# Gated linear attention and product-key experts: sums over d in four column groups, values spread as four-byte numbers

### Which function is being tuned?

```python
q, k = silu(x @ Wq), silu(x @ Wk);  v = x @ Wv;  f = sigmoid(x @ Wf1 @ Wf2)
def step(S, qkvf):                       # S: 16 heads x 16 (d) x 16 (dv)
    S = ft[..., :, None] * S + kt[..., :, None] * vt[..., None, :]
    ot = einsum('bhk,bhkv->bhv', qt, S)  # the sum over d
og = rmsnorm(o * sigmoid(x @ Wg1 @ Wg2)) * norm_weight
x = x + og @ Wo
# experts: product keys pick 8 of 4096 experts per head, rows of down_embed and up_embed
h = softmax(scores) * gelu(x . down_embed[indices]);  out = sum of h * up_embed[indices]
```

### What does the change do?

The split into three parts and its stacking are gone; the spread takes v in four bytes over all 128 partitions. The sums over d are taken four units at a time, each into 32 columns of the array and its own 32 partitions of `o_ps`, and the rows of Wo, norm_weight and Wg2 are permuted to suit. In the fold the maximum of `down` is taken in two halves at the end of the attention, the constant row's matmuls and its three parts come earlier, and half of the low parts of `up` are made at the start of the experts.

```diff
-LAG = 6
+FOUR = 4
+NBATCH = UNITS // FOUR
...
-        sel = sb("sel", [3 * QUAD, 4, P], bf16)
-        red = sb("red", [P, D, P])
+        sel = sb("sel", [P, D, P])
+        red = sb("red", [P, FOUR, QUAD])
...
-            def third_part(n, g):
...
-                    nc.scalar.activation(v_f[:, g, :], bank[:], ACT.Copy, scale=w_scl[:, 4:5])
-                    nc.scalar.activation(v_p[:, 0, g, :], bank[:], ACT.Copy, scale=w_scl[:, 4:5]).then_inc(s_ppfree, 1)
+                    evac(n, b, 2 + g, v_f[b][:, g, :], ACT.Copy, w_scl[:, 4:5])
...
-            def head_rest(n, b, g):
-
-                dve.wait_ge(s_ppfree, n * PP_STEPS + 3 + g)
-                nc.vector.scalar_tensor_tensor(v_r[:, g, :], pp[(b * PP_STEPS + 2 + g) % 2][:], w_scl[:, 4:5], v_p[:, 0, g, :],
-                                               ALU.mult, ALU.subtract).then_inc(s_vr, 1)
...
+            dve.wait_ge(s_down, 16)
+            down_magnitude(0)
             both(tail_ogn, n)
+            down_magnitude(1)
             both(tail_x1, n)
...
-                    if step in (4, 5) and 0 in halves:
-
-                        pe.wait_ge(s_vr, n * EG + step - 3)
...
-                nc.tensor.matmul(vb[(u - aways(u)) % 2][:], sel[:, u % 4, :], v_s[b][:, u % D // 4, u // D, :], start=True,
+                nc.tensor.matmul(vb[(u - aways(u)) % 2][:], sel[:, u % D, :], v_f[b][:, u // D, :], start=True,
                                  stop=True).then_inc(s_vb, 1)
...
-            def reduce(n, u):
-                pe.wait_ge(s_prod, n * UNITS + u + 1)
-                if u % D == 0 and not (none_before(n) and u == 0):
-
-                    pe.wait_ge(s_og, n * EG + u // D)
-                nc.tensor.matmul(o_ps[:], red[:, u % D, :], prod[:, u % NPROD, :],
-                                 start=u % D == 0, stop=u % D == D - 1).then_inc(s_red, 1)
+            def reduce(n, k):
+
+                pe.wait_ge(s_prod, n * UNITS + FOUR * k + FOUR)
+                if k % FOUR == 0 and not (none_before(n) and k == 0):
+
+                    pe.wait_ge(s_og, n * EG + k // FOUR)
+                for j in range(FOUR):
+                    last = nc.tensor.matmul(o_ps[QUAD * j:QUAD * (j + 1), :], red[:, k % FOUR, :],
+                                            prod[:, (FOUR * k + j) % NPROD, :], start=k % FOUR == 0, stop=k % FOUR == FOUR - 1)
+                last.then_inc(s_red, 1)
...
                     if not away(u):
                         spread(n, b, u)
-                    if u >= LAG:
-                        reduce(n, u - LAG)
-                    elif tail:
-                        reduce(n - 1, UNITS - LAG + u)
+                    if u % FOUR == 0:
+                        if u >= NPROD:
+                            reduce(n, u // FOUR - 2)
+                        elif tail:
+                            reduce(n - 1, NBATCH - 2 + u // FOUR)
...
-            magnitude(stage[:].rearrange("p a b -> p (a b)"))
+            magnitude(down_mx[:])
             scale(0, 0).then_inc(s_ds, 1)
...
-            up_low(1)
-            up_low(2)
             dve.wait_ge(s_mh, 1)
             nc.vector.scalar_tensor_tensor(m_w[:, 1], mf[:], scl[:, 2:3], m_w[:, 0], ALU.mult, ALU.subtract)
-            up_low(3)
...
+            up_low(1)
+            dve.wait_ge(s_uh, NUP)
...
             places(2)
+            for j in range(2, 4):
+                ls = slice(j * ELO // 4, (j + 1) * ELO // 4)
+                last = nc.vector.scalar_tensor_tensor(up_s[:, 1, ls], stage[:, ls], scl[:, 4:5], up_s[:, 0, ls],
+                                                      ALU.mult, ALU.subtract)
+            last.then_inc(s_ul, 1)
             normal(2)
```

More of the change, by code:

```diff
@@ L72, in attention @@
 def attention(nc, x, wq, wk, wv, wo, wf1, wf2, wg1, wg2, norm_w, c_ident, c_sel, c_red, c_bm, down, x1_dram, x2t_dram, v_dram,
-              cacc, ident, stage):
+              cacc, ident, stage, down_mx):
     x_v = x.rearrange("b (ts p) e -> b p ts e", p=P)
@@ L93, in sem @@
             return ctx.enter_context(nc.semaphore(name))
-        sel_f = sb("sel_f", [3 * QUAD, 4 * P])
-        sel = sb("sel", [3 * QUAD, 4, P], bf16)
-        red = sb("red", [P, D, P])
+        sel = sb("sel", [P, D, P])
+        red = sb("red", [P, FOUR, QUAD])
         bm = sb("bm", [P, P])
@@ L131, in attention @@
         g_s = [sb(f"g_s{b}", [P, EG, TILE]) for b in range(BATCH)]
[L132 to L135, removed]
+        v_f = [sb(f"v_f{b}", [P, EG, TILE]) for b in range(BATCH)]
         kv = sb("kv", [P, 2, TILE])
@@ L175, in attention @@
         s_ppfree = sem("s_ppfree")
-        s_vsplit = sem("s_vsplit")
-        s_vs = sem("s_vs")
         s_vb = sem("s_vb")
@@ L210, in attention @@
         s_ws = sem("s_ws")
-        s_vr = sem("s_vr")
-        s_v2 = sem("s_v2")
         s_xl = sem("s_xl")
         CARRIES = UNITS // 4
-        STACKED = 12 * 16
         WLOADS = 13
@@ L247, in _ @@
         def _(sp):
-            for dst, src in ((ident[:], c_ident), (sel_f[:], c_sel), (red[:].rearrange("p a b -> p (a b)"), c_red),
+            for dst, src in ((ident[:], c_ident), (sel[:].rearrange("p a b -> p (a b)"), c_sel), (red[:].rearrange("p a b -> p (a b)"), c_red),
                              (bm[:], c_bm)):
@@ L277, in store @@
                 sp.dma_start(x1_v[b, :, bass.ts(it, SUB), :], x1[:]).then_inc(s_x1st, 16)
[L279 to L288, removed]
             def put_values(n, b):
-                sp.wait_ge(s_vr, (n + 1) * EG)
-                sp.dma_start(v_dram[b].rearrange("g p t -> p g t"), v_f[:]).then_inc(s_vst, 16)
+                sp.wait_ge(s_ppfree, n * PP_STEPS + 2 + EG)
+                sp.dma_start(v_dram[b].rearrange("g p t -> p g t"), v_f[b][:]).then_inc(s_vst, 16)
             def spread_values(n, b, a):
@@ L308, in _ @@
             put_values(0, 0)
-            stack(0, 0)
             for a in range(NVD):
@@ L322, in during @@
                         load_res(n, it, b)
-                    if u == 23 and head:
-                        stack(n + 1, 1 - b)
                     if u == 30 and tail:
@@ L388, in heavy @@
                     if u >= NPROD or not none_before(n):
-                        pool.wait_ge(s_red, n * UNITS + u - NPROD + 1)
+                        pool.wait_ge(s_red, n * NBATCH + (u - NPROD) // FOUR + 1)
                     nc.gpsimd.tensor_tensor(prod[:, u % NPROD, :], state[:, u % NS, :], q_s[b][:, u // D, :],
@@ L395, in heavy @@
                         head_rstd(n + 1)
-                    if head and u in (18, 19):
-                        third_part(n + 1, u - 18)
                     if tail and u == 20:
@@ L401, in _ @@
             head_rstd(0)
-            for g in range(EG):
-                third_part(0, g)
             def body(it, first, last):
@@ L485, in values @@
                 if not none_before(n):
-                    act.wait_ge(s_vsplit, n)
-                    act.wait_ge(s_vs, n * STACKED)
                     act.wait_ge(s_vst, n * 16)
+                if not (isinstance(n, int) and n < 2):
+                    act.wait_ge(s_vb, (n - 1) * NK)
                 for g in range(EG):
-                    act.wait_ge(s_ppfull, n * PP_STEPS + 3 + g)
-                    bank = pp[(b * PP_STEPS + 2 + g) % 2]
-                    nc.scalar.activation(v_f[:, g, :], bank[:], ACT.Copy, scale=w_scl[:, 4:5])
-                    nc.scalar.activation(v_p[:, 0, g, :], bank[:], ACT.Copy, scale=w_scl[:, 4:5]).then_inc(s_ppfree, 1)
+                    evac(n, b, 2 + g, v_f[b][:, g, :], ACT.Copy, w_scl[:, 4:5])
             def thin(n, b):
                 evac(n, b, 4, low[:], ACT.Copy, w_scl[0:48, 5:6])
[L499 to L503, removed]
             def query(n, b, g):
@@ L558, in during @@
                 if head:
-                    second_part(n + 1)
                     thin(n + 1, 1 - b)
@@ L591, in _ @@
             query(0, 0, 0)
-            second_part(0)
             query(0, 0, 1)
@@ L614, in _ @@
             dve.wait_ge(s_wload, 16 * WLOADS)
-            nc.vector.tensor_copy(sel[:].rearrange("p a b -> p (a b)"), sel_f[:])
             for c in range(EG):
@@ L656, in head_low @@
                                                ALU.mult, ALU.subtract).then_inc(s_xl, 1)
-            def head_rest(n, b, g):
-                dve.wait_ge(s_ppfree, n * PP_STEPS + 3 + g)
-                nc.vector.scalar_tensor_tensor(v_r[:, g, :], pp[(b * PP_STEPS + 2 + g) % 2][:], w_scl[:, 4:5], v_p[:, 0, g, :],
-                                               ALU.mult, ALU.subtract).then_inc(s_vr, 1)
             def tail_gate(n, b, g):
-                dve.wait_ge(s_red, n * UNITS + (g + 1) * D)
+                dve.wait_ge(s_red, n * NBATCH + (g + 1) * D // FOUR)
                 dve.wait_ge(s_ppfree, n * PP_STEPS + PP_STEPS)
@@ L750, in heavy @@
                         head_low(n + 1, 1 - b, u - 5)
-                    if head and u in (11, 13):
-                        head_rest(n + 1, 1 - b, (u - 11) // 2)
```

(88 more changed lines are left out.)

### What does the profiler show before the change?

How to read it: one execution, slowest core, us unless ns; L and a number is a source line. 1 busy time by engine, 2 the same in 40 slices (tenths; PEclk the granted TensorE clock), 3 DMA queues, 4 the chain that set the end, 5 groups by cost and what they waited for, 6 DMA issues and landing times.

```text
span 3098.0 us, 104713 instructions
## 1 busy us (share of the span) xinstructions
PE 2845.7 (92%) x39235; PEld 2073.5 (67%) x39235; DVE 2741.4 (88%) x8174; ACT 1882.7 (61%) x3575; POOL 1889.2 (61%) x2194
## 2 busy tenths in 40 slices
PE   5899888899888855699999999999999999999999
PEld 2344444444443334588888888888888888888888
DVE  4989999888999846799999999999999999999996
ACT  5455555545555331577776777677777767776764
POOL 3999898988889810355555555555555555555554
PEclk8999999989999886899999999999999999999999
DMA  4233333333333230000000000000000000000000
GB/s 154 87 108 111 99 93 96 107 92 105 99 100 92 72 111 16 15 16 23 23 18 21 23 23 16 23 23 18 21 23 23 18 21 23 23 18 21 23 15 16
DMA packets 118541, 157.28 MB, mean 51 GB/s; under 512 B 15168, under 2 KB 82656, under 8 KB 117568
## 3 DMA queue, kind: packets, MB, share of 16 engines
q1 hardware_dynamic: 118208, 152.10, 16.1%
HBM read 105.92 MB, written 33.55 MB: 45 GB/s over the span
## 4 chain that ended last, share of the span: by engine, by line
PE 56%; DVE 2%; issue 1%; ACT 0%; DVEq 0%; POOL 0%; POOLq 0%
PE ps_h L1709 7%; PE ps_a L1723 7%; PE ps_o L1734 7%; PE ps_o L1736 7%; PE ps_o L1735 7%; PE ps_h L1711 7%; PE ps_h L1710 7%; PE ps_s L1688 5%; PE ps_s L1685 1%; DVE stage L1860 0%; DVE uh L1847 0%; DVE i L1789 0%; DVEq L1851 0%; DVE vl L1850 0%; PE ps_s L1697 0%
## 5 line engine op out<-in xcount | busy, mean ns | idle before, releaser
L1513 POOL TENSOR_TENSOR gp<-stage,gp 128x512 f16<-128x512 f32 x512 | 593.5, 1159 | 863.3 <-DVE uh L1847 498.5
L1709 PE MATMUL ps_h<-ext,down_t 128*128 128x128 f16 x4096 | 718.6, 220 | 11.0 <-ACT stage L1603 11.0
L1710 PE MATMUL ps_h<-ext,down_t 128*128 128x128 f16 x4096 | 717.2, 220 | 0.0
L1711 PE MATMUL ps_h<-ext,down_t 128*128 128x128 f16 x4096 | 717.1, 220 | 0.0
L390 POOL TENSOR_TENSOR prod<-state,q_s 128x512 f32<-128x512 f32 x512 | 642.4, 1268 | 107.8 <-DVE state L726 106.6
L1603 ACT ACTIVATE stage<-ps_h,scl 128x512 f32<-128x512 f32 x512 | 350.1, 684 | 456.8 <-PE ps_h L1711 450.4
L884 PE MATMUL o_ps<-prod,red 128*128 128x512 f32 x1024 | 537.9, 616 | 49.0 <-DVE og L667 46.7
L1734 PE MATMUL ps_o<-up_s,gp 128*128 128x256 f16 x2048 | 558.6, 273 | 8.5 <-POOL gp L1513 5.1
L1736 PE MATMUL ps_o<-up_s,gp 128*128 128x256 f16 x2048 | 558.7, 273 | 0.0
L1735 PE MATMUL ps_o<-up_s,gp 128*128 128x256 f16 x2048 | 558.6, 273 | 0.0
L1709 PEld LDWEIGHTS ps_h<-ext,down_t 128*128 128x128 f16 x4096 | 402.4, 98 | 46.1 <-ACT stage L1603 11.1
(11 more groups left out here) (227 smaller groups left out, 5511.3 us busy)
## 6 DMA issues: line engine op xcount, KB each, us to landing
v_d<-v_dram SPq DMA_DIRECT2D x192, 256.0 KB
v_s<-v_p SPq DMA_DIRECT2D x192, 64.0 KB, 2.0
x_in<-in_L_attn_x SPq DMA_DIRECT2D x16, 512.0 KB, 4.1
v_dram<-v_f SPq DMA_DIRECT2D x16, 512.0 KB, 3.1
x_res<-in_L_attn_x SPq DMA_DIRECT2D x16, 512.0 KB, 6.1
x2t_dram<-x2t SPq DMA_DIRECT2D x16, 512.0 KB, 3.0
x_dram<-x SPq DMA_DIRECT2D x16, 512.0 KB, 4.2
exs<-x2t_dram SPq DMA_DIRECT2D x64, 128.0 KB, 2.2
```

The lines of the kernel that those rows point to most:

```text
L1513: nc.gpsimd.tensor_tensor(gp[i][:, 1, :, ts], gh[i][:, j], gp[i][:, 0, :, ts], ALU.subtract).then_inc(s_gl, 1)
L1709: nc.tensor.matmul(out_k, down_t[:, 0, c, l, :], xt[i][:, 0, c, :], start=c == 0, stop=False)
L1710: nc.tensor.matmul(out_k, down_t[:, 0, c, l, :], xt[i][:, 1, c, :], start=False, stop=False)
L1711: last = nc.tensor.matmul(out_k, down_t[:, 1, c, l, :], xt[i][:, 0, c, :], start=False, stop=c == EG - 1)
```

### How long did it take before?

| | |
|---|---|
| time, median of 3 | 3094.26 us (3090.32 to 3101.61) |
| profiled execution, its own time | 3099.86 us, span 3098.0 us |
| granted TensorE clock, mean | 0.968 of full speed |
| busy of the span | PE 92%, DVE 88%, POOL 61%, ACT 61% |
| 130 to 600 us (attention), busy of 470 us | PE 419.0, DVE 430.5, POOL 424.4, ACT 254.7; clock 0.99 |
| 600 to 1130 us (attention), busy of 530 us | PE 454.1, DVE 443.3, POOL 436.2, ACT 252.9; clock 0.94 |
| 1130 to 1300 us (fold, start of the experts), busy of 170 us | PE 102.7, DVE 119.1, POOL 23.3, ACT 60.3; clock 0.72 |
| 1300 to 3098 us (experts), busy of 1798 us | PE 1783.9, DVE 1667.7, POOL 927.8, ACT 1254.3; clock 1.00 |
| one attention tile, first kv operation to the next tile's | 67.8 us (631.52 to 699.30) |

### What was expected?

The prediction took VectorE to set the attention's pace, with TensorE close behind. From 3094 us it took 24 for the tiles and 14 for the fold and ends, giving 3056 us, 8 in 10 within 3010 to 3092.

### Faster or slower?

The edit hardly moved the run time (-0.44%).

The changed kernel takes 3083.16 us (median of 4, 3082.07 to 3085.86) against 3096.02 us before (median of 4): a ratio of 0.9956, with a 95% interval of 0.9939 to 0.9972. It is faster by about 13 us, a third of the 38 us that were forecast.

The account below looks back on a forecast made before the run.

Parts of the forecast that it names:

- The four-byte spread holds TensorE 0.86 us instead of 0.22: In the attention, each spread holds TensorE about 0.86 us instead of 0.22; twenty per tile add 12.8 us.
- Four column groups: The attention's 32 sums per tile, 27.5 us before, would take TensorE 6.9 us fully overlapped, 17 us with only neighbours overlapping.
- the forecast's way to 3210 us: Attention column groups run one after another, TensorE exceeds VectorE, tiles take some 8 us longer; chance of slower overall 0.13.
- VectorE's two v_r operations lie on the path: In each attention tile VectorE loses 1.46 us of v_r work; expected 1.5 to 2.5 us per tile, 24 to 40 over 16.
- The longer spread takes some of it back: In the attention, the longer four-byte spread reduces the tiles' gain of 24 to 40 us, so 24 was taken.
- The clock is mostly at 2.4 GHz: In the attention, the granted clock was taken to be mostly 2.4 GHz.
- The fold and the ends bring 14 us: The 8.6 us maximum leaves the fold's path; with the attention's shorter start and end, about 14 us gained.
- Most of the 4.6 us moved into the start of the experts returns: Two of four up_s operations, 4.6 us, move from the fold to the experts' start, where most was expected to return.

### Why was the prediction right in direction and wrong in size?

The forecast was 3056 us, 38 us less than before; 3083.16 us were measured, 13 us less. Its mechanism for the gain was that VectorE sets the pace of the attention, loses two operations of 0.73 us per tile, and finds TensorE lighter.

- *The four-byte spread holds TensorE 0.86 us instead of 0.22.* Right: 0.86 us between starts in the trace.
- *Four column groups: between 0.86 us a batch, if all run at once, and 2.15 us, if only neighbours overlap.* The batch takes 0.99 us, close to the lower bound; four sums took 3.44 us before, at 0.86 us each. The sums did not run one after another, so the forecast's way to 3210 us did not arise. By the Trainium skill ("TensorE: Matmul & The Clock Gate", section "Measured speedup vs the span model") three column tiles of 512 columns gave a speedup of 2.38. The trace here agrees in kind, with 3.44 / 0.99 = 3.5 for four groups of four-byte numbers.
- *VectorE's two v_r operations lie on the path, so a tile gets 1.5 to 2.5 us shorter, 24 us over 16 tiles.* This is the step that failed. The work went, but the steady tile stayed: 64.8 us before, 64.9 after on average. VectorE's waits for the spread values nearly doubled, from 26.6 to 51.9 us in the same 470 us, 3.5 us per tile. With the attention changed alone and the fold as before, the kernel took 0.9986 of the time before (0.9974 to 0.9997), about 4 us less, where the tiles alone were to give 24. Also, the tile of 67.8 us that the forecast set its gain against was a slower one, in a stretch where the mean clock was 0.91 to 0.95; most were 64.8 us.
- *The longer spread takes some of it back.* Said, but not priced: it was rounded into the 24 us. With the spread done on one 16-bit part the ratio fell from 0.9956 to 0.9816, so the longer spread costs about 43 us, 2.7 us per tile. It was booked as load on TensorE, which TensorE could bear. That it acts as delay instead is read from the trace and not separated by a run: TensorE has 8.5 us of long stops per tile to spare, while VectorE waits 7.2 us per tile for spread values.
- *The clock is mostly at 2.4 GHz.* True of before (0.99 from 130 to 600 us and 0.94 from 600 to 1130), and taken for after as well, where it is 0.92 and 0.89; this is what was missing altogether. Relieved of the sums, TensorE runs through its fixed order until it stands: 4.7 us until ScalarE has made the queries of the next tile, 3.8 us until it has made that tile's normalised input, in each tile. In the windows after these pauses the granted clock is 0.57 and 0.50, the 1.2 GHz level for most or all of the time, and a spread queued behind the resumed matmuls comes up to 2.2 us late. With both pauses filled by four useless matmuls each the clock stayed at 1.00 there and the ratio fell to 0.9828 (0.9783 to 0.9873): about 40 us, 2.5 us per tile. The Trainium skill says that a kernel whose bursts are parted by waits can lose the high clock in every iteration ("TensorE: Matmul & The Clock Gate", section "HAM oscillation — how this bites in real kernels"). The trace agrees, with two drops in the tile looked at and a mean of 0.92 over seven of them.
- *The fold and the ends bring 14 us.* The fold itself is 11.5 us shorter in the profiles; by the two ratios, 0.9956 with the new fold and 0.9986 with the old, it is worth about 9 us. The attention's start is 5.5 us shorter and its end 3.5 us longer. Near enough, and the fold is most of the whole gain.
- *Most of the 4.6 us moved into the start of the experts returns.* Open. From the end of the fold to the experts' first output matmul it is 94.9 us, against 93.6 in the kernel before, but against 89.7 in the run with the changed attention and the old fold, by which all of it would have returned.

The main cause of the measured outcome: the attention's tile did not get shorter. What the lighter sums and VectorE's shorter list set free is taken back by two costs of nearly the same size, the longer spread (about 43 us by the run with a 16-bit spread) and TensorE's low clock (about 40 us by the run with filled pauses). What is left of the gain is mostly the fold, about 9 of the 13 us. The two costs are separate in part: with the pauses filled and the short spread together the ratio was 0.9695, 2.61% below the changed kernel, where the single gains sum to 2.68%, but the tile fell to 60.4 us only, where the single gains sum to 58.8, and the clock still dropped, to 0.61 and 0.50. Removing just the two waits, by making the queries and the normalisation earlier, gave nothing (3086.69 us): TensorE then stood 3.7 us for the normalised result of the attention and 2.9 us for the squares that its norm needs, and the clock fell behind those. That it is the lighter sums that open the pauses is read from the traces, where their work falls from 255.4 us in 500 to 62.0 in 462; no run kept the old sums beside the new spread.

One thing stays open, and it is about half as large as the whole gain. The steady experts took 6.8 us longer in the changed kernel's profile (1782.9 against 1776.1 us) though their loop is unchanged. So the attention up to the fold, 10.2 us shorter in the profiles, gives less in the whole time. Across the profiled kernels here the experts took 1773 to 1787 us. Idle time of TensorE without a releaser in the profile does not account for it: 5.3 us after and none before, but 8.2 us with the pauses filled, where the experts were shortest. What sets it was not tried.

### What carries over to other kernels?

When an engine that works through a fixed order is relieved, look for where it will stand next: its new pauses can lower its clock, and the first thing queued behind them may be what the slowest engine is waiting for. Price an operation that another engine waits for by its length, not only by the load it adds. And before setting a gain against the length of a period, read several periods, so as not to take a slow one for the rule.

### What did the runs show of the hardware that was not expected?

- Four four-byte sums into four column groups, two passes each, took 0.99 us; four of the same into all 128 columns 3.44 us, at 0.86 us each.
- Work that computes nothing needed, 3.5 us twice per tile, made the kernel about 40 us faster through the clock: 1.00 instead of 0.50 to 0.57 in the windows behind the pauses.
- The length of a pause alone does not tell whether the clock falls. It fell behind pauses of 4.7, 3.8, 3.7 and 2.9 us, but also behind one of 2.07 us, with the pauses filled and the short spread together. In the kernel before it stayed at 1.00 through a tile with a pause of 2.42 us, and fell to 0.50 for 12 us in another whose longest was 2.43 us, with TensorE busy throughout those 12 us.
